# Negated score maxima turned and placed in two halves, the first inside the ramp of an attention

## The edit

The maxima of chunk 0's queries are final after block `FIRST_C - 1` of a group, those of chunk 1 after its last block. Each half is now negated, cut, turned, copied and placed by itself, with a semaphore for each half's placement; the second pass waits for a half at the first step of its chunk. In the ramp the first half is turned after block 20; the second half is turned at place 4 of group 0's second pass. Later groups turn each half six places after its last block (before: the whole three places after). The six blocks of group 1 that stood at the ramp's end go one each to the first six places of group 0. SyncE issues group 0's second half after the loads of groups 2 and 3. `mT` lies in the room of `xn`.

```diff
-        mT = sb("mT", [P, 2, P], BF16)
+        mT = xn[:, 0:1, :].rearrange("p a n -> p (a n)").bitcast(BF16).rearrange("p (g c n) -> p g c n", g=2, c=CHUNKS)
...
-            AHEAD, TURN_LAG = 0.17, 3
+            AHEAD, TURN_LAG = 0.17, 6
...
-            last = max(i for i in range(4 * len(PASS2)) if (1, len(PASS1) - 1) in DEAL[i // 4][i % 4])
-            TURN_MAX = last + TURN_LAG
+            FIRST_C = len([b for b in PASS1 if b[0] == 0 and b[5] < 4])
+            at = lambda b: next(i for i in range(4 * len(PASS2)) if (1, b) in DEAL[i // 4][i % 4])
+            TURN_FIRST = 4
+            TURN = [min(at(b) + TURN_LAG, 4 * len(PASS2) - 1) for b in (FIRST_C - 1, len(PASS1) - 1)]
+            assert EARLY < FIRST_C and TURN_FIRST < TURN[0] < TURN[1]
+            FIRST_DEAL, nth = [[[] for _ in range(4)] for _ in PASS2], 0
+            for i in range(4 * len(PASS2)):
+                here = DEAL[i // 4][i % 4]
+                for _ in range(sum(1 for ahead, b in here if ahead == 1) + (1 if i < EARLY else 0)):
+                    FIRST_DEAL[i // 4][i % 4].append((1, nth))
+                    nth += 1
+                FIRST_DEAL[i // 4][i % 4] += [(ahead, b) for ahead, b in here if ahead == 2]
+            assert nth == len(PASS1)
...
+                if b == 20:
+                    assert not rest and b >= FIRST_C
+                    FRONT.append(("turn", 0))
+            START = len(PASS1)
...
-                def place(g):
-                    sp.wait_ge(mT_ready, g + 1)
+                def place(g, c):
+                    sp.wait_ge(mT_ready, CHUNKS * g + c + 1)
                     for side in range(sides):
-                        of = 96 // sides
-                        sp.dma_start(aug_q[m_row + side * rows:m_row + side * rows + 3, g % SLOTS],
-                                     mT[of * side:of * side + of, g % 2, :]).then_inc(placed[g % 2], 16)
+                        of = 3 * per_c // sides
+                        sp.dma_start(aug_q[m_row + side * rows:m_row + side * rows + 3, g % SLOTS, c],
+                                     mT[of * side:of * side + of, g % 2, c, :]).then_inc(placed[c][g % 2], 16)
...
-                place(0)
+                place(0, 0)
                 wait_stored(sp, len(JOBS))
                 for g in range(2, SLOTS):
                     load(g)
                     if gates:
                         load_gates(g)
+                place(0, 1)
                 for g in range(groups):
                     if g + 1 < groups:
-                        place(g + 1)
+                        for c in range(CHUNKS):
+                            place(g + 1, c)
...
-                    if k == 0 and pair == 0:
-                        pe.wait_ge(placed[g % 2], 16 * sides * (g // 2 + 1))
+                    if j == 0 and pair == 0:
+                        pe.wait_ge(placed[c][g % 2], 16 * sides * (g // 2 + 1))
...
-                def turn_max(g):
-                    pe.wait_ge(mp_ready, g + 1)
-                    if g == 0:
+                def turn_max(g, c):
+                    pe.wait_ge(mp_ready, CHUNKS * g + c + 1)
+                    if (g, c) == (0, 0):
                         pe.wait_ge(v_kept, TILES)
-                    bank = ring_bank() if g else MISC
-                    pe.transpose(psb(bank, 96, P), mparts_sb[:], idb[:]).then_inc(turned, 1)
+                    bank = MISC if (g, c) == (0, 0) else ring_bank()
+                    pe.transpose(psb(bank, 3 * per_c, P), mparts_sb[:, c * 3 * per_c:(c + 1) * 3 * per_c], idb[:]).then_inc(turned, 1)
...
+                    elif what == "turn":
+                        turn_max(0, 0)
                     else:
                         pass1(0, n)
-                turn_max(0)
-                for b in range(EARLY):
-                    pass1(1, b)
                 pe.wait_ge(p1_free, START)
                 pe.wait_ge(mT_ready, 1)
                 for g in range(groups):
@@ -1474,11 +1488,13 @@
                                 pass2(g, k, place)
                             elif place == 2 and prev[0] >= 0:
                                 values(*prev)
-                            for ahead, b in DEAL[k][place]:
+                            for ahead, b in pl.deal(g)[k][place]:
                                 if g + ahead < groups:
                                     pass1(g + ahead, b)
-                            if 4 * k + place == TURN_MAX and g + 1 < groups:
-                                turn_max(g + 1)
+                            if g == 0 and 4 * k + place == TURN_FIRST:
+                                turn_max(0, 1)
+                            if 4 * k + place in TURN and g + 1 < groups:
+                                turn_max(g + 1, TURN.index(4 * k + place))
...
-                def minus_max(g):
+                def minus_max(g, c):
                     dve.wait_ge(p1_free, n1[0])
                     m = mx[:, g % 2]
-                    settle(dve.tensor_tensor(m[:, 0, 4:, :], m[:, 0, 4:, :], m[:, 1, 4:, :], ALU.max))
-                    of = GH * TILES // sides
+                    if c:
+                        settle(dve.tensor_tensor(m[:, 0, 4:, :], m[:, 0, 4:, :], m[:, 1, 4:, :], ALU.max))
+                    of = per_c // sides
                     for side in range(sides):
-                        settle(dve.tensor_scalar(nm[:, side * of:side * of + of].rearrange("p (c h t) -> p c h t", c=CHUNKS, h=per_tile),
-                                                 m[:, 0, :, side * per_tile:(side + 1) * per_tile].rearrange("p (c t) h -> p c h t", c=CHUNKS),
+                        at = c * per_c + side * of
+                        settle(dve.tensor_scalar(nm[:, at:at + of].rearrange("p (h t) -> p h t", h=per_tile),
+                                                 m[:, 0, 4 * c:4 * c + 4, side * per_tile:(side + 1) * per_tile].rearrange("p t h -> p h t"),
                                                  -1.0, None, ALU.mult))
                     if g:
-                        dve.wait_ge(mT_ready, g)
-                    part = lambda r: mparts[:, :, r]
-                    nm_view, nres_view = (a[:].rearrange("p (s n) -> p s n", s=sides) for a in (nm, nres))
+                        dve.wait_ge(mT_ready, CHUNKS * (g - 1) + c + 1)
+                    part = lambda r: mparts[:, c, :, r]
+                    nm_view, nres_view = (a[:, c * per_c:(c + 1) * per_c].rearrange("p (s n) -> p s n", s=sides) for a in (nm, nres))
                     settle(dve.tensor_copy(part(0), nm_view))
                     settle(dve.tensor_tensor(nres_view, nm_view, part(0), ALU.subtract))
                     settle(dve.tensor_copy(part(1), nres_view))
                     dve.tensor_tensor(part(2), nres_view, part(1), ALU.subtract).then_inc(mp_ready, 1)
...
+                def keep_max(g, c):
                     n_turned[0] += 1
                     dve.wait_ge(turned, n_turned[0])
-                    bank = p1_bank(n1[0]) if g else MISC
+                    bank = MISC if (g, c) == (0, 0) else p1_bank(n1[0])
                     if g >= 2:
-                        dve.wait_ge(placed[g % 2], 16 * sides * (g // 2))
-                    dve.tensor_copy(mT[0:96, g % 2, :], psb(bank, 96, P)).then_inc(mT_ready, 1)
-                    dve.wait_ge(mT_ready, g + 1)
-                    if g:
+                        dve.wait_ge(placed[c][g % 2], 16 * sides * (g // 2))
+                    dve.tensor_copy(mT[0:3 * per_c, g % 2, c, :], psb(bank, 3 * per_c, P)).then_inc(mT_ready, 1)
+                    dve.wait_ge(mT_ready, CHUNKS * g + c + 1)
+                    if (g, c) != (0, 0):
                         n1[0] += 1
                         dve.engine_nop().then_inc(p1_free, 1)
...
+                    elif what == "turn":
+                        dve.wait_ge(v_kept, TILES)
+                        dve.memset(ps[:, ACC, :], 0.0).then_inc(clean, 1)
+                        keep_max(0, 0)
                     elif what == "max":
                         maxima(0, n)
-                dve.wait_ge(v_kept, TILES)
-                dve.memset(ps[:, ACC, :], 0.0).then_inc(clean, 1)
-                minus_max(0)
-                keep_max(0)
-                for b in range(EARLY):
-                    maxima(1, b)
+                        if n == pl.FIRST_C - 1:
+                            minus_max(0, 0)
+                minus_max(0, 1)
                 for g in range(groups):
                     for k in range(len(PASS2)):
                         for place in range(4):
-                            for ahead, b in DEAL[k][place]:
+                            for ahead, b in pl.deal(g)[k][place]:
                                 if g + ahead < groups:
                                     maxima(g + ahead, b)
-                                    if b == len(PASS1) - 1:
-                                        minus_max(g + ahead)
-                            if 4 * k + place == TURN_MAX and g + 1 < groups:
```

(37 more changed lines are left out.)

## The program it belongs to

```python
scores = jnp.einsum('bhqd,bhkd->bhqk', q, k) * scale      # + c_i - c_j in the second one
scores = jnp.where(causal, scores, -jnp.inf)
p = jax.nn.softmax(scores, axis=-1)
out = jnp.einsum('bhqk,bhkd->bhqd', p, v)
```

## The kernel as it stood

| what | value |
|---|---|
| median of 3 runs | 2015.16 us (2013.95 to 2021.14) |
| profiled execution: time, span | 2016.65 us, 2015.0 us |
| TensorE (PE) busy | 1738.0 us, 86% |
| VectorE (DVE) busy | 1368.7 us, 68% |
| ScalarE (ACT) busy | 1053.4 us, 52% |
| granted clock, mean | 0.935 |
| ramp of the second attention, 386 to 424 us: PE, DVE busy, clock | 28.98, 27.11 of 38 us, 0.77 |
| one later group of it, 456 to 484 us: PE, DVE busy, clock | 26.27, 25.13 of 28 us, 1.00 |

### Profiler output for the unedited kernel

How to read it: one execution, slowest core, us unless ns; L and a number is a source line. 1 busy time by engine, 2 the same in 40 slices (tenths; PEclk the granted TensorE clock), 3 DMA queues, 4 the chain that set the end, 5 groups by cost and what they waited for, 6 DMA issues and landing times. The chain is left out here.

```text
span 2015.0 us, 33167 instructions
## 1 busy us (share of the span) xinstructions
PE 1738.0 (86%) x12188; PEld 956.3 (47%) x12196; DVE 1368.7 (68%) x2953; ACT 1053.4 (52%) x1845; POOL 243.9 (12%) x389
## 2 busy tenths in 40 slices
PE   7778989989998998977767898988999899898777
PEld 5633337534443753436453343753444376343646
DVE  6658835388884648838755883538888464883876
ACT  6443664436667433655444366443666743365544
POOL 0020220000000001125142022000000000123514
PEclk9987999979999997998887899997999999799888
DMA  7046010311100136000103600031110013600010
GB/s 230 29 120 92 2 38 9 100 50 35 35 3 4 43 103 89 2 1 1 32 23 109 103 2 24 22 97 53 35 32 5 2 45 92 100 2 1 1 31 22
DMA packets 60669, 91.59 MB, mean 45 GB/s; under 512 B 12724, under 2 KB 46564, under 8 KB 59748
## 3 DMA queue, kind: packets, MB, share of 16 engines
q1 hardware_dynamic: 60504, 89.42, 18.5%
HBM read 65.04 MB, written 23.56 MB: 44 GB/s over the span
## 5 line engine op out<-in xcount | busy, mean ns | idle before, releaser
L1559 DVE TENSOR_REDUCE mx<-ps 128x1 f32<-128x512 f32 (+4 forms) x1248 | 731.8, 645 | 140.3 <-PE ps L1329 114.7
L1537 ACT ACTIVATE probs<-ps 128x1024 f32<-128x1024 f32 (+3 forms) x640 | 492.1, 824 | 358.8 <-PE ps L1354 259.1
L1323 PE MATMUL ps<-arena_k,arena_q 61*128 61x512 bf16 (+7 forms) x1536 | 423.4, 351 | 22.9 <-DVE mx L1559 15.0
L1354 PE MATMUL ps<-arena_q,arena_k 99*128 99x512 bf16 (+7 forms) x1536 | 342.8, 332 | 17.7 <-DMA arena_q<-mT 7.4
L1387 PE MATMUL ps<-probs,v_aug 128*9 128x512 f32 (+7 forms) x2560 | 272.3, 498 | 13.0 <-ACT u_sb L1525 11.5
L1323 PEld LDWEIGHTS ps<-arena_k,arena_q 96*128 96x128 bf16 (+1 forms) x1536 | 128.8, 100 | 321.1 <-DVE mx L1559 230.0
L1329 PE MATMUL ps<-masks 64*128 64x128 bf16 (+5 forms) x1120 | 193.4, 243 | 0.0
L1354 PEld LDWEIGHTS ps<-arena_q,arena_k 99*128 99x128 bf16 (+1 forms) x1536 | 116.8, 97 | 124.2 <-ACT probs L1537 43.8
L680 ACT ACTIVATE sd<-var 128x1 f32<-128x1 f32 x144 | 29.2, 203 | 227.7 <-DVE var L633 227.7
L1329 PEld LDWEIGHTS ps<-masks 64*128 64x128 bf16 (+1 forms) x1120 | 102.7, 104 | 36.6 <-issue 7.9
L1600 DVE RECIPROCAL rec<-ps 128x16 f32<-128x16 f32 x64 | 16.1, 251 | 152.4 <-PE ps L1396 152.4
(11 more groups left out here) (189 smaller groups left out, 2964.0 us busy)
## 6 DMA issues: line engine op xcount, KB each, us to landing
parts_scratch<-arena_q SPq DMA_DIRECT2D x30, 384.0 KB, 3.9
arena_q<-parts_scratch SPq DMA_DIRECT2D x72, 128.0 KB, 8.0
wL_lo<-wlo_scratch SPq DMA_DIRECT2D x4, 2144.0 KB, 7.8
parts_scratch<-attn_tok SPq DMA_DIRECT2D x12, 384.0 KB, 2.7
arena_k<-parts_scratch SPq DMA_DIRECT2D x12, 384.0 KB, 7.2
wA<-in_wA SPq DMA_DIRECT2D x3, 1024.0 KB, 7.5
arena_q<-parts_scratch SPq DMA_DIRECT2D x48, 64.0 KB, 2.7
arena_k<-parts_scratch SPq DMA_DIRECT2D x12, 256.0 KB, 8.9
```

Source lines behind the costliest of these rows:

```text
L1323: mm = pe.matmul(bank[:, h, :], aug_q[r0:r0 + rows1, s, t // 4, slot + h, t % 4 * P:(t % 4 + 1) * P], aug_k[r0:r0 + rows1, s, half, slot + ...
L1354: return pe.matmul(ps[:, bank + a, 0:N], aug_k[r0:r0 + rows2, s, j // 4, slot, j % 4 * P:(j % 4 + 1) * P], aug_q[r0:r0 + rows2, s, c, slot ...
L1537: act.activation(prob(i)[:, :, 0:N], ps[:, b:b + 2, 0:N], ACT.Exp, scale=scale).then_inc(exp_done, 1)
L1559: dve.tensor_reduce(mx[:, g % 2, half, t, h0:h0 + per], ps[:, bank, 0:per * n].rearrange("p (h n) -> p h n", h=per), AX, ALU.max).then_inc ...
```

## Timing with the edit

The kernel now needs 2.7% more time.

The changed kernel takes 2071.32 us (median of 4 runs, 2063.73 to 2075.17) against 2018.15 us before (4 runs): a ratio of 1.0267 with an interval of 1.0246 to 1.0287. It is slower by 53 us. The profiled execution, the quickest of the four, has a span of 2062.1 us against 2015.0.

What follows compares the result with a forecast made beforehand. TensorE limits most of an attention, but where the change acts, VectorE's maxima in the ramp, then the DMA queue's order decide. 2015 plus 27 (second attention's stalls) minus 13 (steady groups) gave near 2029 us, range 2012 to 2044.

Steps and rivals of the forecast that it cites:

- the two terms beside it: Beside the second attention's queue loss: first and third attentions, put at zero, and the steady groups, a gain of 13 us.
- The second attention: Second half lands near 447 behind loads of groups 2 and 3; PE stands 12 us later, twice, 27 us with low clock.
- The first and third attention: Loads are few issues, but the placement queues behind their bytes; that eats the ramp's gain, so zero for those four.
- the ramp's gain: Final scores start near 420.4 instead of 424.25 us, moved maxima take back 2.7; 1 to 2 us per ramp, six ramps.
- The later groups: Steady groups: later turn and early first-half placement remove 27 us of PE waits; after added transposes and VectorE work, 13 us remain.
- the 14: Steady groups: cost taken off the 27 us, for 26 more transposes of about 0.3 us and something for VectorE; 13 remain.
- The way to the other side: Queue finishes its loads sooner, second half lands in time; ramps' 9 and steady 13 us remain, 1993 us; faster 0.12.

## Review

### Why the prediction was wrong

The forecast was slower, at 2029 us, in a range of 2012 to 2044; measured were 2071.32 us. The main cause of the outcome was named. Of the two terms beside it, one was put at zero and cost 14.7 us, and the other was forecast as a gain of 13 us and became a loss of 8.3.

**The main cause is SyncE's order: group 0's second half of the negated maxima is placed behind the loads of groups 2 and 3, and TensorE stands before the second chunk of queries in all six attentions, 34.8 us in sum.** With that placement moved between the two loads, and nothing else, the kernel took 2024.42 us: 46.9 of the 53 us were gone. That kernel is called the repaired one below.

- *The second attention was right in its mechanism and near in size.* The prediction said that the loads hold the queue until about 444 us, that TensorE gets its second half near 447, and that two such stalls cost 27 us. The placement was issued at 447.17, and TensorE went on at 449.94 after a wait of 12.56 us, in a trace in which this attention's first maximum came 3.2 us later than before (395.95 against 392.72). Against the kernel before, ramp and group 0 of the two rows grew by 12.2 and 11.0 us, 23.2 in sum; moving the placement took 13.3 and 15.1 us from them.
- *The first and third attention were mis-sized.* The prediction said that the placement waits behind the loads' bytes and that this just eats the ramp's gain, so zero for those four. Against the kernel before, the four grew by 14.7 us. Against the repaired kernel they are 4.4, 5.4, 6.2 and 1.1 us longer, 17.2 in sum, of which 9.7 are the waits themselves (2.31, 2.21, 4.50 and 0.69). The mechanism is in the trace: SyncE idle from 169.84 us, the placement issued at 178.84, DMA busy at 0.99 until 184.5, TensorE released at 186.46. The Trainium skill, page "DMA: Bandwidth & Descriptors", section "Queues, rings and completion order", states that a DMA's semaphore increment lands only after every earlier write of the same DMA engine. By that rule a placement of 12 KB is no earlier than the loads before it on its engines; the trace agrees, with 7.6 us from issue to release. What the prediction left out there is what follows the stall: in the first attention of the second row the 7 us from the stall's end on had a granted clock of 0.53, and with the placement moved the 7 us from the same scores on had 1.00. How much of the 7.5 us beyond the waits is the clock's, no run isolated.
- *The ramp's gain came out in sum, not one by one.* Forecast were 1 to 2 us for each ramp, 9 in all. In the repaired kernel, ramps and groups 0 took 369.1 us against 376.8, so 7.7 us less. But 4.1 of these lie in the second attention of the second row, where the kernel before took 2 us more than in the first row (65.4 against 63.5), and the other five gained 0.3 to 1.1 us. That the sum is near the forecast is in part luck.
- *The later groups went the other way, and this is the step that failed by most.* The prediction took 13 us off them: 27 us of waits at the turn and for the placement would go, less 14 for more transposes and VectorE work. They took 8.3 us more (710.6 against 702.3). What failed is the 14, the price of the halves. With the halves turned at the old distance of three places in the repaired kernel, the later groups took 733.2 us, so there the halves cost 30.9 us and not 14; turning six places after the last block gives back 22.6, where 27 had been forecast. Two halves cost seven more VectorE instructions in a group of the second attention (six of the negating and cutting, one copy; busy 26.1 against 25.1 us), and TensorE now waits for a maximum instead: 1.7 us in a group where it had waited 0.2. With three of these instructions left out of the repaired kernel the group fell from 29.10 to 28.47 us and the whole by 13.4 us. With the turns at the old distance the group took 29.72 us, so there the halves cost 1.3 us against the 28.4 us before, and the later turn gives back 0.6. The prediction had allowed 14 us over 26 groups, about 0.5 each.
- *Why halves do not halve.* An instruction of the cutting on 128x32 elements took 181 to 192 ns before (medians), one on 128x16 takes 175 to 176. The Trainium skill, page "VectorE: DVE Perf Modes", section "The TRN2 errata", says that operations that read SBUF carry a fixed cost per instruction; the trace agrees, half the elements save under a tenth.
- *The way to the other side.* The prediction named it: if the second half landed in time, both gains would remain and the time would be 1993 us. In the repaired kernel it did land in time, and the time was 2024.42 us: the ramps gave 7.7 us, but the later groups took 8.3 us more instead of 13 less.

The sum by profile: 23.2 us for the second attention (forecast 27), 14.7 for the other two (zero), 8.3 for the later groups (13 less), 46.2 of the 47.1 us between the profiled executions. What stays open are the 7.4 us by which the repaired kernel is still above the kernel before (2024.42 against 2017.02, its median beside those runs). In its profiled execution the attentions are only 0.6 us longer and the stretches outside them 7.2, and these stretches ranged from 936.0 to 945.1 us over the profiled executions, with 936.9 in the changed kernel; no run isolated this.

### What to carry to other kernels

A small DMA that the next stage waits for belongs ahead of bulk loads in its queue: ask both when the issuing engine comes to it and which bytes it lands behind. Splitting small work in two to start earlier nearly doubled its instructions here (15 instead of 8 on VectorE in a group of the second attention), while each cost nearly the same; before doing so, look at whether the engine that runs them is already 88% busy where they go (25.13 of 28.5 us here). A wait that disappears from one line has been won only if the stretch is shorter: here TensorE's waits in a group were 0.8 us at the turn, 0.6 for placements and 0.2 for a maximum, and then 1.7 us for a maximum alone.

### What the runs showed of the hardware that was not expected

A stall of TensorE was followed by a stretch at a lower clock. In five of the six groups 0 the 6 us from the second chunk's first exp on had a granted clock of 0.54 to 0.81 behind waits of 2.2 to 12.6 us; behind the sixth, of 0.69 us, the clock was 1.00, as it was in all six of the kernel with the placement moved. Against that kernel, ramp and group 0 with a stall of 2.21 us took 5.4 us longer, and with one of 4.50 us 6.2; that the clock makes the difference is argued from these rows and not isolated by a run. In the second attention one group's load and gates, 28 issues, hold SyncE for about 13.5 us (from one row of gates at 432.41 us to the next at 445.90), while the DMA engines are busy for a share of only 0.21 (420 to 447 us): the limit is the issuing, not the bytes.
